# Attention mask added on VectorE by a fused add and maximum, with a new order of VectorE and ScalarE in each attention step, and row statistics by aggregation

## The chip, the cores and the metric

One core of one Trainium2 chip. The metric is the device time of one execution in microseconds; three runs of the kernel before stand in the table below, and one more was profiled.

## What is computed

A gated cross-attention block and a gated, quantised feed-forward block over 8 batches of 256 rows of 256 numbers, with 4 heads of 64. Cut to what matters:

```python
def reference(x, ctx_1024, mask_BxSxS2_bf1, g_xattn, g_ffn, Wq, Wkv, Wo, w_gate, w_up, w_down):
    def xattn(x, context, mask):
        q = heads(x @ Wq); k, v = heads(context @ Wkv)
        attn = einsum('bhnd,bhmd->bhnm', q, k) * SCALE
        attn = where(mask[:, None, :, :], attn, -inf)
        return merge(einsum('bhnm,bhmd->bhnd', softmax(attn), v)) @ Wo
    def ffn(x):                      # act_qdq: 16-bit fake quantisation by the tensor's largest magnitude
        x = act_qdq(x)
        up, gate = act_qdq(x @ lpbq(w_up).T), act_qdq(x @ lpbq(w_gate).T)
        gate = act_qdq(gate * fixed_u16(sigmoid(gate)))
        return act_qdq(gate * up) @ lpbq(w_down).T        # lpbq: 4-bit weights, one scale per block of 32
    x = x + tanh(g_xattn[0]) * xattn(layernorm(x), ctx_1024, mask_BxSxS2_bf1)
    return x + tanh(g_ffn[0]) * ffn(layernorm(x))
```

## The kernel before

The program of each engine is written out by hand, and each instruction that another engine needs raises a semaphore; the order of the work on an engine is the order in the text. Nine attention steps, u = 0 to 8, form a software pipeline over the batches. Step u projects batch u (transposes of context and normalised x, then key, query and value projections), scores batch u-1 (scores, softmax), and finishes batch u-2 (transposed probabilities times values, output projection, residual). Steps 0 and 1 lack the later parts, step 8 the projections. Behind them comes the feed-forward part, which the diff touches only in cutting one helper of POOL in three.

**TensorE** in step u (`step`, from L658): transposes of the probabilities of heads 0 and 1 (L671), of the context (L687), of heads 2 and 3, then scores of half 0 of the rows: two matmuls of an identity with the mask as numbers (L702) start the sums in PSUM, twelve matmuls with 64 rows each (L707) add the products in three passes (high times high, high times low, low times high). Then the transposes of x (L725), scores of half 1, probabilities times values (L738), and the key, query, output and value projections, all by `passes` (L653). The score places in PSUM, `s_ps`, are free for the next step when the exponentials have read them.

**VectorE** (`step`, from L1021): copy of the fourth head's transposed probabilities (L1060), low half of the context (L1038, as all low halves), statistics of the rows of the batch that was finished in the step before (L997), row maximum of half 0 straight from PSUM (`row_max_of`, L1043 and L1047), aggregation of the statistics (L1003, L1005), low half of the normalised x, row maximum of half 1, reciprocal of the row sums (L1052), low halves of output, key and query, the residual (L1095), the largest magnitude of the second normalisation (L1018). Work on the feed-forward weights is put in at named places: `weight_max` (L1104) at the end of steps 2, 3 and 4, `input_scales` at "sums" in step 4 and `down_scales` at "sums" in step 5, ahead of the low half of the output. Row statistics of the first normalisation (`row_stats`, L968 to L979) are eight small instructions for each of four parts of x.

**ScalarE** (`step`, from L443): copies of three transposed heads (L448), high halves of context and x, exponentials of half 0 (L464, from PSUM, the sum over the row taken beside them), high half of the output, exponentials of half 1, high half of the key, the two normalisations (L440, L432), values (L492). In steps 5 and 6 it also rounds weights by way of integers (L498, L504). In step 1 the key's copy stands between two pairs of exponentials (`keys_first`).

**POOL**: constants, the root of the variance by a power (`inverse_root`, L279), low halves of weights (`low_of`, L287), the mask as numbers (L292: 0 or -1e30), then in each step the roots of the second normalisation (L314 to L318), the division of the probabilities by their sums (`divide`, L307, two halves), and in steps 4 to 6 products with the weights (L327, L342). **SyncE** issues the loads; none is moved.

## Time and profile before

| | us |
|---|---|
| median of 3 runs (lowest, highest) | 280.98 (280.54, 281.22) |
| the profiled execution, its own time | 282.36 |
| its span, first to last instruction | 280.5 |
| busy: TensorE, VectorE, ScalarE, POOL | 252.8, 226.6, 190.2, 113.7 |
| attention steps 3 to 7 | 42.33 to 110.78 |

The profile is one execution on the chip. Its page gives busy shares; its views give the busy time of each engine in chosen windows, the chain of work that ended last, and the instructions of an engine in order of time. Engines that are idle but not waited for cost nothing, so the chain and the waits decide.

### The profile page before, as it was taken

The numbers are of one execution on the slowest core, as the hardware profiler recorded it, in microseconds if no ns is written. First come the engines' busy times: TensorE is split into PE (matmuls) and PEld (weight loads), VectorE is DVE, ScalarE is ACT, GpSimd is POOL, SyncE is SP. The second block draws the span as 40 slices with busy tenths as digits, with TensorE's granted clock in tenths as the row PEclk, the third lists the DMA queues.
The fourth block names the chain that finished last, engine by engine and source line by source line (L and its number), as shares of the span: only waits on it lengthen the run. The fifth ranks groups of instructions, "written<-read, shape, count | busy, mean of one in ns | idle before, by whom it ended". The sixth has DMA issues, their size and how long they took to land.

```text
span 280.5 us, 5071 instructions
## 1 busy us (share of the span) xinstructions
PE 252.8 (90%) x1874; PEld 178.3 (64%) x1874; DVE 226.6 (81%) x394; ACT 190.2 (68%) x340; POOL 113.7 (41%) x101
## 2 busy tenths in 40 slices
PE   5896999999999999986999999998985888979995
PEld 5875797969797979575755554443432333658884
DVE  3779798799896776787768554599999899999983
ACT  3455765867989967576256646999999991545730
POOL 4546061617779996102120740699602200001230
PEclk9798999999999999998899999999999999979999
DMA  6894101010100000000500000000000991001675
GB/s 235 247 358 174 41 0 40 0 37 0 37 1 1 1 0 0 0 2 20 207 2 0 0 0 0 4 0 1 0 0 7 200 209 35 0 0 11 76 100 118
DMA packets 10146, 15.18 MB, mean 54 GB/s; under 512 B 912, under 2 KB 6032, under 8 KB 10128
## 3 DMA queue, kind: packets, MB, share of 16 engines
q0 software_dynamic: 1728, 4.72, 10.2%
q1 hardware_dynamic: 7856, 9.44, 10.0%
q10 hardware_dynamic: 544, 0.79, 0.8%
q8 instruction: 10, 0.16, 0.2%
q14 instruction: 8, 0.07, 0.1%
HBM read 8.13 MB, written 3.67 MB: 42 GB/s over the span
## 4 chain that ended last, share of the span: by engine, by line
PE 52%; DVE 20%; ACT 18%; issue 6%; DMA 2%; POOL 1%; ACTq 0%; DVEq 0%
PE pair L653 21%; PE s_ps L653 14%; PE pair L671 4%; ACT xqT L593 4%; PE s_ps L707 3%; PE pair L738 3%; ACT u_sb L582 2%; ACT w_in L597 2%; ACT prob L464 2%; DVE smax L1043 2%; PE pair L643 2%; DMA wkv_sb<-in_L_xattn_Wkv 2%; DVE g_sb L1300 2%; PE s_ps L702 1%; PE pair L725 1%
## 5 line engine op out<-in xcount | busy, mean ns | idle before, releaser
L653 PE MATMUL s_ps<-xqT,w_in 128*128 128x512 f16 (+1 forms) x240 | 54.2, 379 | 1.5 <-ACT u_sb L582 1.4
L653 PEld LDWEIGHTS s_ps<-xqT,w_in 128*128 128x128 f16 (+1 forms) x240 | 22.9, 98 | 29.3 <-issue 3.4
L464 ACT ACTIVATE prob<-s_ps,neg_max 128x256 f32<-128x256 f32 x64 | 29.7, 489 | 5.9 <-DVE neg_max L1047 5.9
L307 POOL TENSOR_TENSOR prob<-prob,inv_sum 128x1024 f32<-128x1024 f32 x14 | 26.5, 1896 | 16.7 <-DVE inv_sum L1052 16.7
L648 PE MATMUL pair<-wdT,ident 128*128 128x512 f16 x116 | 26.2, 379 | 4.1 <-DVE row_max L1300 2.4
L371 POOL TENSOR_SCALAR gq<-g_sb,f_gate,ones 128x1024 int16<-128x1024 f32 x12 | 23.1, 1942 | 13.0 <-DVE f_gate L1243 13.0
L393 POOL DMA_DIRECT2D out_x<-w_in x6 | 5.2, 873 | 49.0 <-DVE w_in L1347 49.0
L648 PEld LDWEIGHTS pair<-wdT,ident 128*128 128x128 f16 x116 | 11.3, 99 | 17.8 <-DVE row_max L1300 3.4
L327 POOL TENSOR_TENSOR w_nat<-w_nat,blk 128x1536 f32<-128x1536 f32 x6 | 16.7, 2792 | 8.7 <-DVE xq L1212 8.5
L1043 DVE TENSOR_REDUCE smax<-s_ps 128x4 f32<-128x1024 f32 x16 | 19.5, 1220 | 0.6 <-PE s_ps L707 0.4
L653 PE MATMUL s_ps<-wdT,u_sb 128*128 128x256 f16 x144 | 17.9, 289 | 2.0 <-DVE u_sb L1340 2.0
L314 POOL TENSOR_TENSOR rstd<-var_eps,minus_half 128x2 f32<-128x2 f32 x8 | 5.6, 697 | 32.0 <-DVE var_eps L1005 32.0
L653 PEld LDWEIGHTS s_ps<-wdT,u_sb 128*128 128x128 f16 x144 | 14.7, 103 | 5.1 <-DVE u_sb L1340 2.3
L555 ACT ACTIVATE g_sb<-s_ps 128x512 f32<-128x512 f32 x16 | 9.5, 597 | 11.1 <-PE s_ps L653 10.9
L1221 DVE TENSOR_REDUCE chunk_max<-g_sb (+1 forms) x3 | 10.1, 3353 | 8.4 <-ACT g_sb L555 8.4
L707 PEld LDWEIGHTS s_ps<-kT,qT 64*128 64x128 f32 x192 | 12.4, 186 | 6.8 <-issue 6.8
L653 PE MATMUL pair<-wdT,u_sb 128*128 128x256 f16 x144 | 16.2, 273 | 0.1
L1266 DVE CUSTOM_DVE_ANT_0 g_sb<-uq 128x2048 f32<-128x2048 int16 x6 | 15.9, 2642 | 0.5 <-ACT uq L588 0.3
L653 PE MATMUL pair<-wkv,ctxT 128*128 128x256 f32 x96 | 13.6, 294 | 2.7 <-DVE kT L1038 2.7
L671 PE MATMUL pair<-ident,prob 128*128 128x128 f32 x112 | 15.7, 286 | 0.3 <-ACT probT L448 0.3
L707 PE MATMUL s_ps<-kT,qT 64*128 64x256 f32 x192 | 15.7, 296 | 0.0
L1261 DVE TENSOR_REDUCE row_max<-u_sb 128x1 f32<-128x2048 f32 x6 | 13.7, 2280 | 2.3 <-ACT u_sb L582 2.2
(183 smaller groups left out, 627.1 us busy)
## 6 DMA issues: line engine op xcount, KB each, us to landing
uq<-u_sb POOLq DMA_DIRECT2D x6, 512.0 KB, 9.3
ctx_sb<-in_ctx SPq DMA_DIRECT2D x8, 256.0 KB, 4.0
out_x<-x_all SPq DMA_DIRECT2D x8, 256.0 KB, 3.2
out_x<-w_in POOLq DMA_DIRECT2D x6, 256.0 KB, 4.1
x_all<-in_x SPq DMA_DIRECT2D x1, 1024.0 KB, 10.7
w_nat<-in_L_ffn_w_gate SPq DMA_DIRECT2D x1, 768.0 KB, 12.4
w_nat<-in_L_ffn_w_up SPq DMA_DIRECT2D x1, 768.0 KB, 14.5
w_nat<-in_L_ffn_w_down SPq DMA_DIRECT2D x1, 768.0 KB, 12.7
```

Of the source, the lines that this page charges most:

```text
L307: pool.tensor_tensor(prob[:, qt, :, :], prob[:, qt, :, :], inv_sum[:, qt * H:(qt + 1) * H].unsqueeze(2).to_broadcast([P, H, M]), ALU.mult) \
L327: return pool.tensor_tensor(w if out is None else blocks(out, m).rearrange("p (n k) -> p n k", k=BLOCK), w, number, ALU.mult)
L371: pool.tensor_scalar(gq[:, ft, cols], g_sb[:, ft, cols], f_gate[:, ft:ft + 1], ones[:, 0:1], ALU.mult, ALU.mult) \
L464: last = act.activation(prob[:, qt, h, :], s_ps[qt][:, h, :], ACT.Exp, bias=neg_max[:, qt, h:h + 1], scale=SCALE, accum_out=psum_row[:, k: ...
L593: act.activation(uq_abs[ft % len(uq_abs)], u_sb[:, ft, :], ACT.Abs, scale=f_up[:, ft:ft + 1]).then_inc(s["uq_abs_done"], 1)
L648: pe.matmul(bank[4], ident16[:, :], wdT[0][:, 0:TT, :].rearrange("p f n -> p (f n)"), start=True, stop=True)
L653: mm = pe.matmul(dst, w, r, start=start and n == 0, stop=n == len(pairs) - 1)
L671: mm = pe.transpose(pt_ps[h % 2][:, kt * S + qt * P:kt * S + (qt + 1) * P], prob[:, qt, place(h), kt * P:(kt + 1) * P], ident[:, :])
L707: mm = pe.matmul(s_ps[qt][:, place(h), :], qT[e][a:a + HD, hp, qt * P:(qt + 1) * P], kT[f][a:a + HD, hp, :], start=False, stop=n == len(PA ...
L1043: dve.tensor_reduce(smax[:, qt, 0:2, 0:2], s_ps[qt][:, :, :].rearrange("p (a b) m -> p a b m", a=2), AX.X, ALU.max) \
L1261: return dve.tensor_reduce(row_max[:, ft:ft + 1], u_sb[:, ft, :], AX.X, ALU.max, apply_absolute_value=True)
L1266: dve.tensor_tensor_reduce(g_sb[:, ft, :], gq_abs[ft % 2], rq[ft % 2], 1.0, 0.0, ALU.mult, ALU.max, top_in[:, 1, ft:ft + 1]) \
```

## The change

The mask matmuls leave TensorE. On VectorE, four instructions for each half add the mask to the scores of one head, write the sum to `prob` in SBUF and keep the row's maximum; the exponentials then read `prob` and write it in place. So the scores' PSUM is free when VectorE has read it. The score matmuls run pair of heads by pair of heads. The transposes of the first head wait for each half's division by itself.

On VectorE the two row maxima now stand on either side of the context's low half; the statistics of a finished batch are taken at the end of its own step; the key's low half goes ahead of the second reciprocal, and the two halves of each weight maximum and the scales are spread over steps 2 to 6. On ScalarE the key's copy stands between the pairs of exponentials in every step, the high halves of two weights are moved in steps 0 and 1, and the normalisation for step 2 goes to the end of step 1. `row_stats` becomes an aggregation for each row tile and one sum, with the minus sign taken by POOL, which also takes the roots of part 2 ahead of the first division, waits for VectorE's low half of the key weights before its own of the value weights, and has its weight parts cut over three steps. Warm-up matmuls: 34 in place of 30 at the start, none in place of 6 behind the context, 8 in place of 6 behind x.

```diff
-WARM_START, WARM_CONTEXT, WARM_FIRST, WARM_XQ, WARM_GATE = 30, 6, 6, 35, 16
+WARM_START, WARM_FIRST, WARM_XQ, WARM_GATE = 34, 8, 35, 16
+LOWEST = -3e38
...
@@ POOL
                 if n > 1:
+                    pool.tensor_tensor(minus_mean[:, part], mean_var_eps[:, part, 0], minus_one[:, part], ALU.mult).then_inc(s["minus_done"], 1)
+                    pool.wait_ge(s["minus_done"], n - 1)
                     pool.wait_ge(s["rstd_done"], n)
...
+            pool.wait_ge(s["minus_one_done"], 1)
             inverse_root(LN_PARTS[0], 1)
-            pool.wait_ge(s["minus_one_done"], 1)
+            pool.wait_ge(s["wk_lo"], 1)
             low_of("wkv_hi", 2, wkv_sb, wkv, slice(D, 2 * D), "wv_lo")
...
             low_of("wo_hi", 1, wo_sb, wo, slice(0, D), "wo_lo")
+            inverse_root(LN_PARTS[2], 3)
...
             divide(0)
-            inverse_root(LN_PARTS[2], 3)
             divide(1)
...
-                if u in (5, 6):
-                    weight_parts(u - 5)
+                if u == 5:
+                    weight_high(0)
+                    weight_relative(0)
+                if u == 6:
+                    weight_low(0)
+                    weight_high(1)
+                if u == 7:
+                    weight_relative(1)
+                    weight_low(1)
...
@@ ScalarE
-                        last = act.activation(prob[:, qt, h, :], s_ps[qt][:, h, :], ACT.Exp, bias=neg_max[:, qt, h:h + 1],
+                        last = act.activation(prob[:, qt, h, :], prob[:, qt, h, :], ACT.Exp, bias=neg_max[:, qt, h:h + 1],
                                               scale=SCALE, accum_out=psum_row[:, k:k + 1])
...
-                if project and keys_first:
+                if project and score:
                     exponentials(1, range(H // 2))
                     keys()
                     exponentials(1, range(H // 2, H))
...
-                    if u + 1 < B and u != 1:
+                    if u + 1 < B:
                         norm(u + 1)
...
-            step(0, 0, True, False, False, (None, lambda: high("wq", wq_sb, wq)))
-            step(1, 1, True, True, False, (None, lambda: high("wo", wo_sb, wo)), keys_first=True)
+            step(0, 0, True, False, False, (lambda: high("wq", wq_sb, wq),))
+            high("wo", wo_sb, wo)
+            step(1, 1, True, True, False)
...
-            step(2, 0, True, True, True, (None, lambda: norm(2)), normalise=False)
+            step(2, 0, True, True, True, normalise=False)
...
@@ TensorE
-                    for kt in range(KT):
-                        for qt in range(TT):
+                    for qt in range(TT):
+                        if h == 0:
+                            at_least(pe, "norm_done", TT * (u - 2) + qt + 1)
+                        for kt in range(KT):
...
-                if isinstance(u, int) and u == 0:
-                    keep_warm(WARM_CONTEXT)
...
-                    at_least(pe, "exp_done", TT * (u - 2) + qt + 1)
-                    for a in range(2):
-                        pe.matmul(s_ps[qt][:, 2 * a:2 * a + 2, :], ident_bf[:, :], mask_add[:, bass.ds(u - 1, 1), qt, :].to_broadcast([P, 2, M]),
-                                  start=True, stop=False)
-                    for n, (e, f) in enumerate(PASSES):
-                        for h in range(H):
-                            a, hp = (h % 2) * HD, h // 2
-                            mm = pe.matmul(s_ps[qt][:, place(h), :], qT[e][a:a + HD, hp, qt * P:(qt + 1) * P], kT[f][a:a + HD, hp, :],
-                                           start=False, stop=n == len(PASSES) - 1 and hp == H // 2 - 1)
+                    at_least(pe, "smax_done", 2 * (TT * (u - 2) + qt + 1))
+                    for hp in range(H // 2):
+                        for n, (e, f) in enumerate(PASSES):
+                            for half in range(2):
+                                a = half * HD
+                                mm = pe.matmul(s_ps[qt][:, place(2 * hp + half), :], qT[e][a:a + HD, hp, qt * P:(qt + 1) * P],
+                                               kT[f][a:a + HD, hp, :], start=n == 0, stop=n == len(PASSES) - 1)
                     mm.then_inc(s["s_ready"], 1)
...
-                if score and attend:
+                if score:
                     scores(1)
...
@@ VectorE
-            def row_stats(part):
...
+            def row_stats(k):
+
+                for j in range(LN_PARTS[k].start, LN_PARTS[k].stop):
+                    dve.bn_aggr(mean_var_eps[:, j, 0:2], stats[:, j, :]).then_inc(s["aggr_done"], 1)
+                dve.wait_ge(s["aggr_done"], LN_PARTS[k].stop)
+                dve.tensor_reduce(var_eps[:, LN_PARTS[k]], mean_var_eps[:, LN_PARTS[k], 1:3], AX.X, ALU.add).then_inc(s["var_done"], 1)
...
-                    dve.tensor_reduce(smax[:, qt, 0:2, 0:2], s_ps[qt][:, :, :].rearrange("p (a b) m -> p a b m", a=2), AX.X, ALU.max) \
-                        .then_inc(s["smax_done"], 1)
-                    at_least(dve, "smax_done", TT * (u - 1) + qt + 1)
+                    for hp in range(H // 2):
+                        for half in range(2):
+                            p = place(2 * hp + half)
+                            last_of_pair = dve.tensor_tensor_reduce(
+                                prob[:, qt, p, :], s_ps[qt][:, p, :], mask_add[:, bass.ds(u - 1, 1), qt, :].rearrange("p o m -> p (o m)"),
+                                1.0, LOWEST, ALU.add, ALU.max, smax[:, qt, p // 2, p % 2:p % 2 + 1])
+                        last_of_pair.then_inc(s["smax_done"], 1)
+                    at_least(dve, "smax_done", 2 * (TT * (u - 1) + qt + 1))
...
-                if score and not attend:
+                if score:
+                    at_least(dve, "mask_ready", 2 if attend else 1)
                     row_max_of(0)
                 if project:
                     low_part(ctxT, slot[1], "ctxT", u + 1)
-                place_for("context")
-                if attend and normalise:
-                    norm2_stats(u - 1, 1 - b)
-                if score and attend:
-                    row_max_of(0)
-                if attend and normalise:
-                    norm2_variance(u - 1, 1 - b)
+                if score:
+                    row_max_of(1)
                 if project:
                     low_part(lnT, slot[0], "lnT", u + 1)
                 place_for("inputs")
                 if score:
-                    row_max_of(1)
                     inverse_sum(0)
...
+                    if not last:
+                        norm2_stats(u, b)
+                        norm2_variance(u, b)
                 place_for("end")
...
-            step(0, 0, True, False, False, {"context": (lambda: low("wq", wq_sb, wq, "wq_lo"),), "inputs": (lambda: stats_of(1),),
-                                            "queries": (lambda: then(load_stats(2)),)})
-            step(1, 1, True, True, False, {"sums": (lambda: row_stats(LN_PARTS[2]),), "queries": (lambda: then(load_stats(3)),)}, keys_first=True)
+            step(0, 0, True, False, False, {"inputs": (lambda: low("wq", wq_sb, wq, "wq_lo"), lambda: stats_of(1)), "queries": (lambda: stats_of(2),)})
+            step(1, 1, True, True, False, {"queries": (lambda: stats_of(3),)})
             dve.wait_ge(s["tanh_done"], 1)
-            step(2, 0, True, True, True, {"sums": (lambda: row_stats(LN_PARTS[3]),), "end": (lambda: weight_max(0),)}, normalise=False)
-            step(3, 1, True, True, True, {"end": (lambda: weight_max(1),)})
-            step(4, 0, True, True, True, {"sums": (input_scales,), "end": (lambda: weight_max(2),)})
-            step(5, 1, True, True, True, {"sums": (down_scales,)})
-            for u in range(6, B):
-                step(u, u % 2, True, True, True)
+            step(2, 0, True, True, True, {"end": (lambda: weight_max(0, 0), lambda: weight_max(0, 1))}, normalise=False)
+            step(3, 1, True, True, True, {"sums": (lambda: weight_max(1, 0),), "end": (lambda: weight_max(1, 1),)})
+            step(4, 0, True, True, True, {"sums": (input_scales,), "end": (lambda: weight_max(2, 0),)})
+            step(5, 1, True, True, True, {"sums": (lambda: weight_max(2, 1),)})
+            step(6, 0, True, True, True, {"sums": (down_scales,)})
+            step(7, 1, True, True, True)
```

## Rows read from the trace of the kernel before

**Rows 1.** Busy time by windows, attention step 7: engines' busy us (instructions), clock, DMA.
```profile
97.20:110.60 13.40, 13.40 (x118) 11.26 (x117) 10.05 (x22) 8.97 (x26) 12.67 (x8) 1.00 0.00 0
```

**Rows 2.** Chain that ended last: start us, us, engine, tile, line; steps 3 to 7.
```profile
42.33 0.87 PE pair L671 x8
...
55.75 0.87 PE pair L671 x8
...
97.35 0.87 PE pair L671 x8
98.22 0.53 PE pair L687 x4
98.75 0.91 PE pair L671 x8
99.67 0.43 PE s_ps L702 x2
100.10 0.91 PE s_ps L707 x12
101.01 0.58 PE pair L725 x4
...
102.94 1.88 PE pair L738 x16
104.81 5.97 PE pair L653 x48
```

**Rows 3.** Instructions in order of time, step 5: start us, us, engine, line, operation.
```profile
78.17 1.90 POOL L307 TENSOR_TENSOR prob<-prob,inv_sum 128x1024 f32<-128x1024 f32 x1 [0.94 <-DVE inv_sum L1052]
...
78.94 1.18 DVE L1115 TENSOR_TENSOR blk<-blk,inv_rows 128x48 f32<-128x48 f32 x1
...
80.78 0.62 PE L653 MATMUL pair<-wo,outT 128*128 128x256 f32 x3 [0.45 <-DVE outT L1038]
```

**Rows 4.** Instructions in order of time, step 1: VectorE and TensorE.
```profile
22.49 1.76 DVE L975 TENSOR_SCALAR mean<-ln_t 128x4 f32<-128x4 f32 x1
...
25.32 2.41 PE L653 MATMUL pair<-wkv,ctxT 128*128 128x256 f32 x12 [2.73 <-DVE kT L1038]
```

**Rows 5.** Busy time by windows at the start, columns as in the first group.
```profile
5.00:9.00 4.00, 2.23 (x22) 1.85 (x21) 3.61 (x13) 2.27 (x4) 1.99 (x2) 0.99 1.12 343
9.00:12.00 3.00, 3.00 (x19) 2.96 (x17) 2.65 (x12) 0.60 (x1) 1.08 (x1) 0.50 0.90 300
```

**Rows 6.** One line's instructions: the first normalisation, durations in ns (shortest, median, longest).
```profile
L1031 DVE TENSOR_SCALAR xn<-x_all,mean,rstd x2: 402/881/1360, 6.8 to 8.0; 128x256 f32<-128x256 f32 x2
```

**Rows 7.** VectorE's instructions in order of time, step 7.
```profile
100.34 0.69 DVE L1038 TENSOR_TENSOR ctxT<-pair,ctxT 128x512 fp32r<-128x512 f32 x1
100.95 0.74 DVE L997 BATCH_NORM_STATS2 stats<-x_all 128x6 f32<-128x256 f32 x2
101.73 1.23 DVE L1043 TENSOR_REDUCE smax<-s_ps 128x4 f32<-128x1024 f32 x1
102.99 0.16 DVE L1047 TENSOR_SCALAR neg_max<-smax 128x6 f32<-128x6 f32 x1
103.06 0.24 DVE L1003 BATCH_NORM_AGGREGATE mean_var_eps<-stats 128x2 f32<-128x6 f32 x2
```

**Rows 8.** VectorE's fused two-operand instruction in the feed-forward part, in order of time.
```profile
184.03 2.81 DVE L1266 CUSTOM_DVE_ANT_0 g_sb<-uq 128x2048 f32<-128x2048 int16 x1 [0.32 <-ACT uq L588]
...
221.56 2.28 DVE L1300 CUSTOM_DVE_ANT_0 g_sb<-hq_abs,xqT 128x2048 f32<-128x2048 int16 x1
223.77 0.08 DVE L1300 DVE_READ_ACCUMULATOR2_ANT row_max<- 128x1 f32 x1
223.77 2.29 DVE L1300 CUSTOM_DVE_ANT_0 g_sb<-hq_abs,xqT 128x2048 f32<-128x2048 int16 x1
```

**Rows 9.** ScalarE's instructions in order of time, step 7: exponentials, then the output's high half.
```profile
103.18 0.47 ACT L464 ACTIVATE prob<-s_ps,neg_max 128x256 f32<-128x256 f32 x1 [0.96 <-DVE neg_max L1047]
...
105.00 0.61 ACT L473 ACTIVATE outT<-pair 128x512 fp32r<-128x512 f32 x1
```

More of the change, by code:

```diff
@@ L88, in build @@
         stats = sb("stats", [P, NT, 6], f32)
-        ln_t = sb("ln_t", [P, 4, NT], f32)
-        mean = sb("mean", [P, NT], f32)
+        mean_var_eps = sb("mean_var_eps", [P, NT, 3], f32)
         var_eps = sb("var_eps", [P, NT], f32)
@@ L101, in build @@
         minus_mean2 = [sb(f"minus_mean2_{k}", [P, TT], f32) for k in range(2)]
-        minus_one = sb("minus_one", [P, TT], f32)
+        minus_one = sb("minus_one", [P, NT], f32)
         shift2 = [sb(f"shift2_{k}", [P, TT], f32) for k in range(2)]
@@ L266, in _ @@
             pool.memset(minus_one[:, :], -1.0).then_inc(s["minus_one_done"], 1)
-            for a in mean_var_eps2:
+            for a in [mean_var_eps] + mean_var_eps2:
                 pool.memset(a[:, :, 2:3], LN_EPS).then_inc(s["eps_done"], 1)
@@ L332, in weight_product, with weight_high @@
                 weight_times(None, m, 2).then_inc(s["w_prod"], 1)
-            def weight_parts(m):
+            def weight_high(m):
                 pool.wait_ge(s["w_scaled"], 1 + m // 2)
@@ L338, in weight_parts, with weight_relative, weight_low @@
                 weight_times(w16[0], m, 3).then_inc(s["w16_hi"], 1)
+            def weight_relative(m):
                 pool.wait_ge(s["w16_hi"], m + 1)
                 weight_times(None, m, 3).then_inc(s["w_rel"], 1)
+            def weight_low(m):
                 pool.wait_ge(s["w_rel"], m + 1)
@@ L363, in _ @@
             weight_product(2)
-            weight_parts(2)
+            weight_high(2)
+            weight_relative(2)
+            weight_low(2)
             pool.wait_ge(s["g_scaled"], 1)
@@ L441, in norm2, with step @@
                         .then_inc(s["xn2_done"], 1)
-            def step(u, first, project, score, attend, between=(), keys_first=False, normalise=True):
+            def step(u, first, project, score, attend, between=(), normalise=True):
                 if attend:
@@ L452, in step @@
                     for f in between[1:2]:
-                        f()
+                        if f:
+                            f()
                     at_least(act, "tx_ready", u + 1)
@@ L476, in keys @@
                     act.activation(flat(kT[0]), slot[1], ACT.Copy).then_inc(s["kT_hi"], 1)
-                if project and keys_first:
+                for f in between[2:3]:
+                    f()
+                if project and score:
                     exponentials(1, range(H // 2))
@@ L483, in step @@
                     exponentials(1)
-                if project and not keys_first:
+                elif project:
                     keys()
@@ L717, in step @@
                     context_transposes()
-                    scores(1)
                 if project:
@@ L966, in then @@
                 dve.wait_ge(s["dve_step"], steps[0])
-            def row_stats(part):
-                me, mo, ve, vo = (stats[:, part, k] for k in (1, 4, 2, 5))
-                a, b, c, d = (ln_t[:, k, part] for k in range(4))
-                dve.tensor_tensor(a, me, mo, ALU.add)
-                dve.tensor_tensor(b, me, mo, ALU.subtract)
-                then(dve.tensor_tensor(c, ve, vo, ALU.add))
-                dve.tensor_scalar(mean[:, part], a, 0.5, None, ALU.mult)
-                dve.tensor_scalar(minus_mean[:, part], a, -0.5, None, ALU.mult)
-                dve.tensor_tensor(d, b, b, ALU.mult)
-                then(dve.tensor_scalar(c, c, 1.0 / D, LN_EPS, ALU.mult, ALU.add))
-                dve.scalar_tensor_tensor(var_eps[:, part], d, 0.25, c, ALU.mult, ALU.add).then_inc(s["var_done"], 1)
+            def row_stats(k):
[3 more added lines that the diff above has]
+                dve.tensor_reduce(var_eps[:, LN_PARTS[k]], mean_var_eps[:, LN_PARTS[k], 1:3], AX.X, ALU.add).then_inc(s["var_done"], 1)
             def load_stats(k):
@@ L1019, in norm2_max, with step @@
                                   apply_absolute_value=True).then_inc(s["xmax_done"], 1)
-            def step(u, b, project, score, attend, besides={}, normalise=True, last=False, keys_first=False):
+            def step(u, b, project, score, attend, besides={}, normalise=True, last=False):
                 def place_for(name):
@@ L1080, in step @@
                     low_part(outT, pv_ps, "outT", u - 1)
-                if project and keys_first:
+                if project:
                     low_part(kT, slot[1], "kT", u + 1)
@@ L1085, in step @@
                 if project:
-                    if not keys_first:
-                        low_part(kT, slot[1], "kT", u + 1)
                     at_least(dve, "q_ready", u + 1)
@@ L1098, in step, with weight_max @@
                         norm2_max(u - 1)
+                    if not last:
+                        norm2_stats(u, b)
+                        norm2_variance(u, b)
                 place_for("end")
-            def weight_max(m):
+            def weight_max(m, half):
                 dve.wait_ge(s[("wg_in", "wu_in", "wd_in")[m]], 16)
-                dve.tensor_reduce(blk[:, 0, m, :], w_nat[:, m, :, :], AX.X, ALU.max, apply_absolute_value=True).then_inc(s["w_max_done"], 1)
+                ns = slice(half * (WB // 2), (half + 1) * (WB // 2))
+                dve.tensor_reduce(blk[:, 0, m, ns], w_nat[:, m, ns, :], AX.X, ALU.max, apply_absolute_value=True).then_inc(s["w_max_done"], 1)
             def weight_scales(ms, a, n, part):
@@ L1122, in down_scales @@
                 weight_scales(slice(2, 3), CT, DB, slice(2 * FT, 2 * FT + CT))
-            dve.wait_ge(s["eps_done"], 3)
+            dve.wait_ge(s["eps_done"], 4)
             def stats_of(k):
                 then(load_stats(k))
-                row_stats(LN_PARTS[k])
+                row_stats(k)
             def row_d_matrices():
```

10 lines of the change are left out of this document (4 added, 6 removed).

## The prediction, made before the changed kernel ran

> **What bounds the kernel now.** I read the busy time by windows first. In attention step 7 TensorE is busy 13.40 of 13.40 us at the full granted clock, VectorE 10.05, ScalarE 8.97 [rows 1]: a regular step is TensorE's. Then the chain of waits, for where a step begins (the eight probability transposes) and what fills it [rows 2]. Steps 3 and 7 last 13.42 us each (42.33 to 55.75, and 97.35 to 110.78); steps 4 to 6 take 41.60 together, 1.34 more than three of these. Step 7 adds up to: transposes of probabilities 0.87 + 0.91, of context 0.53, of x 0.58, two score groups of 0.91, each behind 0.43 of mask matmuls, probabilities times values 1.88, four projections 5.97; in all 13.42. The mask costs 0.86 of it.
>
> Where that goes is in the timelines. In step 5 the block scales of the weights stand on VectorE ahead of the low half of the attention output; their last product (L1115) waits until POOL's division ends, and TensorE's output projection starts 0.45 us late by the trace's count [rows 3]; step 4 has the same with the input scales. In step 1 the same happens to a four-element statistic: L975 takes 1.76 us beside POOL's division, the key's low half follows it, and TensorE idles 2.73 us before the value projection, which then takes 2.41 us [rows 4]. At the start TensorE is busy 2.23 of the 4 us before 9, and from 9 to 12 its granted clock is 0.50, which is 1.2 GHz [rows 5]; it waits for the first normalised rows, whose second instruction takes 1360 ns, the first 402 [rows 6].
>
> **Parts of the change.** *Mask matmuls out:* 2 x 0.43 = 0.86 us per step where TensorE sets the pace; my regular step is 13.42 - 0.86 = 12.56 [rows 2]. The new order of the 12 score matmuls keeps their number and shape; I cost it at nothing, as the projections of the same rows already add pass after pass into one place at 5.97 / 48 = 0.124 us each.
>
> *Row maxima on VectorE:* one reduction over 1024 columns goes from its start to the next instruction's in 1.26 us (101.73 to 102.99), about 1024 / 0.96 = 1.07 plus 0.19 [rows 7]. Four fused adds with maximum over 256 columns take its place. The trace has that instruction at 2048 columns: 2.21 us to the next, with the accumulator read inside it [rows 8], so 0.08 beyond its columns; at 256 columns 0.267 + 0.08 = 0.35, four 1.40, and with the same wait for its own result 1.52. That is +0.26 per half, sixteen halves. Bounds: 0.35 below; above, the 2.81 us that one took beside POOL [rows 8] give 0.43 by scale. I take 0.35: these read one operand from PSUM and one from SBUF, like the context's low half, which keeps its 0.61 us pitch beside a busy POOL [rows 1, 7].
>
> The Trainium skill speaks against this part: VectorE: DVE Perf Modes, in the section on the TRN2 errata, says a fixed latency is paid per instruction, so that many small tiles pay it each time. As an estimate, its fixed 151 cycles fully exposed would make 0.42 us of each of the eight. The row has 0.08; the first rival is that result.
>
> *Statistics moved:* the rows' statistics (0.78 us for two, 0.24 for their aggregation, with a small sum behind it some 0.35 [rows 7]) leave the place ahead of the row maximum for the end of the step, where VectorE waits for the next transposes (it is busy 10.05 of 13.40 [rows 1]); no cost while it is back before them.
>
> *A regular step, times from its start.* VectorE: fourth transpose's copy 2.5 to 3.1; scores of half 0 end at 0.87 + 0.53 + 0.91 + 0.91 = 3.22, the row maximum runs 3.4 to 4.9, context low to 5.6, second maximum to 7.1, normalised rows' low half started at 7.15 and seen by TensorE 0.73 later, 7.9 (that lag is a low half's start to the matmul that waited on it). TensorE reaches the query projection at 3.22 + 0.58 + 0.91 + 1.88 + 1.49 = 8.1. It fits with 0.2 to spare, the thinnest cover here: each 0.01 us on the fused instruction takes 0.08 of it. ScalarE: four exponentials in 1.82 [rows 9], first half 5.1 to 6.9, output 7.4, two more to 8.3, keys 8.75, the rest to 9.65. The second reciprocal is at 9.8, POOL's division (1.90 [rows 3]) ends at 12.0, wanted at 12.8. That the exponentials now read SBUF I cost at 0 to 0.03 each; this cover absorbs it.
>
> *Steps 3 to 7.* Step 3 takes half a weight maximum (0.9) ahead of the output's low half: that is at 9.4, the projection at 9.6; no wait, 12.56. Step 4 has the input scales: reciprocal sum at 7.85, POOL's division 8.05 to 9.95, L1115 until then, output low to 10.6, output projection at 10.7 in place of 9.6: 13.65. In step 5 ScalarE rounds weights as before and its exponentials start at 6.4, not 5.1; with half a weight maximum the output's low half is at 10.0: 13.15. Step 6 now has rounding and down scales together, as step 5 has today [rows 3]; nothing in that chain gets shorter, so 14.15, a loss of 0.7 against 13.42. Step 7: 12.56. Sum 66.1 against 68.45: -2.4. So of 5 x 0.86 = 4.3 that leaves TensorE, 1.9 goes to VectorE's scales. POOL now has two weight parts in a step, not three: 12.67 busy [rows 1] less two divisions of 1.9 and some 1.1 of roots leaves 7.8 for three, so two take 5.3 and end, from 12.0 on, near 5 in the next step, ahead of the division at 8.
>
> *Start, steps 0 to 2.* Aggregation makes the first variance 0.4 earlier; POOL's subtraction now waits for VectorE's, so both normalisations should take 2 x 0.37 from 6.75 on and end near 7.5, not 8.44 [rows 6]. With less idle time (0.84 us between 6.2 and 9 in place of 1.8) I expect the clock to hold, and the first key projection at 1.5 us and not 2.7. Behind that the walk is VectorE's: query ready at 13.5, statistics and aggregation of the four rows of part 2 (1.4 + 0.5) to 15.4, row maxima to 16.9 and 19.1, normalised low half 19.8, keys 21.5, value projection 21.6 to 23.1 (before, 25.32 to 27.73 [rows 4]). L975's 1.76 is gone; late next is the division of half 1, at 23.9. Step 2 starts there; statistics of part 3 with eight aggregations (3.7) delay its fourth copy to 26.9; maxima 29.0 and 31.2, query projection 32.0, step 3 at 36.5. If the clock does fall once, 37.4. I take 37.0, between the two, against 42.33 [rows 2]: -5.3.
>
> *Step 8:* its first maximum needs neither mask nor statistics ahead of it and starts 0.55 earlier (the mask, and statistics that stood ahead of it) but lasts 0.26 more; the exponentials that set the tail come 0.3 earlier: -0.3. Behind it nothing changes. The 4 and 2 added warm-up matmuls (0.11 each) lie in waits for data; without that cover 0.7.
>
> Sum: -5.3 - 2.4 - 0.3 = -8.0. The profiled execution took 282.36 (span 280.5 and 1.86 around it), so 274.4 in its time; it lies 1.4 over the median of 280.98, and there the forecast is 273.0.
>
> **Rivals.** (1) *The fused instruction costs more than its columns and 0.08.* At 0.44 the normalised low half is 8 x 0.09 = 0.7 late: 0.5 past the cover in steps 3 and 7, 0.7 in the steps where VectorE leads anyway (1, 2, 4 to 6), half of that in step 8, together 4.9: 277.9. For: eight starts in place of two, PSUM as source. Against: the spacing in [rows 8]. (2) *The start's gain is lost.* If POOL still gets between the two normalisations [rows 6], the x transposes start at 8.7, the clock falls as before, step 3 starts at 38.8 and the sum is -6.2: 274.8. Beside it stands the Trainium skill, SBUF — State Buffer, Who interferes with whom: an exclusive lock goes to whoever issues first and is held for the whole instruction. By that rule the second normalisation has it if it starts at 7.1, ahead of POOL's 6.9 plus its issue; the 402 and 1360 ns are such a lock. (3) *Slower: the fused instruction is shut out while POOL works.* One of its kind took 2.81 us beside POOL and 2.28 without [rows 8], and L975 and L1115 stood still for a whole division [rows 3, 4]. The first maximum of a step, at 3.4, would then wait for the weight part that POOL now runs until about 5: 1.6 later, 1.4 past the cover, in steps 5 to 8, 5.6 in all; in step 1 it waits from 15.4 for POOL's subtraction and roots until 17.7, 2.3, and in step 2 about 1 for the last root: 8.9 lost of 8.0 gained, 281.9. The gain is gone once all four of steps 5 to 8 and the start are hit. Against it: these take one operand from PSUM, and low halves do so at an even pitch while POOL works [rows 1, 7]; the shut-out ones read SBUF alone. (4) *The mask is hidden anyway:* every step is paced by VectorE's scales and ScalarE's rounding, steps 3 to 7 gain nothing and only the start and the tail pay, -5.6: 275.4. Against it stands TensorE's full busy time in step 7 [rows 1].
>
> **How the numbers follow.** Forecast as walked, with small misses, 271 to 275: 0.5. (1) 0.2, (2) and (4) together 0.16, (3) 0.06, a better start than walked (clock at full throughout, 269 to 271) 0.08. Range 270 to 278.5, which leaves out rival (3), the worst of (1) and the best of the start. About 0.3% is what a measurement of this kernel tells from no change. Faster 0.88, within 0.05, slower 0.07.
>
> **What would show it.** Fused instructions 0.35 us apart and row maxima 1.5 long; steps 3 and 7 near 12.6, 4 near 13.65, 6 near 14.15 with L1115 under POOL's division; step 3 starting near 37; the two normalisations at about 400 ns each and the clock at 1.00 from 9 to 12. Wrong it would be if the query projection waits for the normalised low half in each step, or if VectorE's statistics at a step's end run past the next transposes.

## The result, and the profile after

The changed kernel took 278.21 us (median of four runs, 276.41 to 279.89) beside 281.10 for the kernel before in the same comparison: ratio 0.9888, 95% interval 0.9848 to 0.9929. Measured again later (e0 below), it took 276.68 beside 281.18, ratio 0.9839 (0.98 to 0.9878). One of its six runs there, 279.73, was in a slower state of the chip at a lower granted clock, and that ratio leaves it out. The ten runs of the changed kernel together have a median of 277.5. So it is faster by some 3 to 4.5 us. The forecast was 273.0; its gain of 8.0 was nearly three times the 2.9 of the first comparison and not quite twice the 4.5 of the second.

The chain that ended last in the changed kernel (start us, us, engine, tile, line), beside [rows 2]. Line numbers are each kernel's own; line 871 of the kernel before is 886 here, the first warm-up of the feed-forward part.

```profile
6.79 1.61 DVE xn L1040 x2
8.45 1.12 PE pair L740 x4
...
24.04 1.91 POOL prob L311
...
38.50 0.87 PE pair L693 x8
...
51.05 0.87 PE pair L693 x8
...
64.81 0.87 PE pair L693 x8
...
78.14 0.88 PE pair L693 x6
...
92.27 0.87 PE pair L693 x8
...
104.86 0.60 ACT v_sb L511
...
115.01 2.56 PE pair L673 x12
...
127.67 0.37 PE pair L886
```

Step 3 starts at 38.50, not 37.0; steps 3, 4, 5, 6 and 7 take 12.55, 13.76, 13.33, 14.13 and 12.59 us, all within 0.2 of the walk. From the end of step 7 to the feed-forward part it is 22.81, where the kernel before took 21.43.

VectorE in step 7, in order of time, beside [rows 7, 8]:

```profile
95.65 0.42 DVE L1055 CUSTOM_DVE_ANT_0 prob<-s_ps,mask_add 128x256 f32<-128x256 f32 x1 [0.33 <-PE s_ps L724]
96.00 0.08 DVE L1055 DVE_READ_ACCUMULATOR2_ANT smax<- 128x1 f32 x1
96.00 0.42 DVE L1055 CUSTOM_DVE_ANT_0 prob<-s_ps,mask_add 128x256 f32<-128x256 f32 x1
...
97.15 0.16 DVE L1061 TENSOR_SCALAR neg_max<-smax 128x6 f32<-128x6 f32 x1
...
99.39 0.68 DVE L1047 TENSOR_TENSOR lnT<-pair,lnT 128x512 fp32r<-128x512 f32 x1
```

The fused instructions stand 0.345 us apart (95.65, 96.00, 96.34), and a row maximum takes 1.50 (95.65 to 97.15). The normalised low half starts 7.12 after the step's start (walk: 7.15).

Busy time by windows (columns as in [rows 1, 5]): step 7, the start, and step 8.

```profile
92.27:104.86 12.59, 12.59 (x115) 10.98 (x113) 9.94 (x35) 9.26 (x26) 10.40 (x8) 1.00 0.00 0
9.00:12.00 3.00, 3.00 (x20) 2.94 (x19) 1.77 (x4) 1.12 (x2) 1.05 (x1) 1.00 0.82 265
...
111.00:114.00 3.00, 1.25 (x16) 1.11 (x17) 2.35 (x6) 3.00 (x12) 0.49 (x3) 1.00 0.00 0
114.00:117.00 3.00, 3.00 (x18) 3.00 (x16) 1.45 (x3) 2.86 (x7) 0.00 (x0) 0.53 0.02 5
```

Step 7 is still TensorE's, full at 1.00. The clock record holds from 9 to 12. In step 8 TensorE is busy 1.25 of 3 us from 111 on, and then its clock is at 0.53 for 3 us: the output projection takes 2.56 on the chain.

The account needs a second pair of traces, those of e0 (changed) and e9 (before) below:

| us | forecast | first traces | e0 against e9 |
|---|---|---|---|
| start of step 3 | -5.3 | 42.33 to 38.50: -3.83 | 40.89 to 37.31: -3.58 |
| steps 3 to 7 | -2.4 | 68.47 to 66.36: -2.11 | 68.46 to 66.36: -2.10 |
| end of step 7 to feed-forward | -0.3 | 21.43 to 22.81: +1.38 | 21.42 to 21.45: +0.03 |
| feed-forward to the end | 0 | +0.26 | +0.25 |
| sum (span) | -8.0 | 280.5 to 276.2: -4.3 | 279.0 to 273.6: -5.4 |

### The profile page after: what moved, and what is told of

It is laid out like the page before. It is cut to its first block, busy times and chain, and to the rows that moved or that the text cites. A ratio compares the mean times of both kernels' runs of the same rounds, so it can differ in the third digit from the quotient of the medians.

```text
span 276.2 us, 5111 instructions
## 1 busy us (share of the span) xinstructions
PE 246.8 (89%) x1842; PEld 176.5 (64%) x1842; DVE 226.0 (82%) x497; ACT 192.6 (70%) x340; POOL 114.2 (41%) x105
## 4 chain that ended last, share of the span: by engine, by line
PE 48%; DVE 21%; ACT 19%; issue 6%; POOL 3%; DMA 2%; ACTq 0%; DVEq 0%; POOLq 0%
PE pair L673 19%; PE s_ps L673 14%; ACT xqT L613 4%; PE pair L693 4%; ACT prob L481 3%; PE s_ps L724 3%; DVE prob L1055 3%; POOL prob L311 2%; ACT u_sb L602 2%; ACT w_in L617 2%; PE pair L753 2%; PE pair L663 2%; DMA wkv_sb<-in_L_xattn_Wkv 2%; DVE g_sb L1310 2%; ACT uq L608 1%
## 5 line engine op out<-in xcount | busy, mean ns | idle before, releaser
L481 ACT ACTIVATE prob<-prob,neg_max 128x256 f32<-128x256 f32 x64 | 31.8, 501 | 6.0 <-DVE neg_max L1061 6.0
L1055 DVE CUSTOM_DVE_ANT_0 prob<-s_ps,mask_add 128x256 f32<-128x256 f32 x64 | 23.2, 419 | 1.7 <-PE s_ps L724 1.6
L673 PE MATMUL pair<-wo,outT 128*128 128x256 f32 x96 | 14.5, 305 | 3.4 <-DVE outT L1047 2.5
L1276 DVE CUSTOM_DVE_ANT_0 g_sb<-uq 128x2048 f32<-128x2048 int16 x6 | 15.9, 2646 | 0.4 <-ACT uq L608 0.3
L673 PEld LDWEIGHTS pair<-wo,outT 128*128 128x128 f32 x96 | 13.2, 208 | 4.3 <-DVE outT L1047 3.1
L673 PE MATMUL pair<-ctxT,wkv 128*128 128x256 f32 x96 | 14.3, 301 | 1.2 <-DVE ctxT L1047 1.2
```

The lines of the kernel that those rows point to most:

```text
L481: last = act.activation(prob[:, qt, h, :], prob[:, qt, h, :], ACT.Exp, bias=neg_max[:, qt, h:h + 1], scale=SCALE, accum_out=psum_row[:, k: ...
L673: mm = pe.matmul(dst, w, r, start=start and n == 0, stop=n == len(pairs) - 1)
L1055: last_of_pair = dve.tensor_tensor_reduce(prob[:, qt, p, :], s_ps[qt][:, p, :], mask_add[:, bass.ds(u - 1, 1), qt, :].rearrange("p o m -> ...
L1276: dve.tensor_tensor_reduce(g_sb[:, ft, :], gq_abs[ft % 2], rq[ft % 2], 1.0, 0.0, ALU.mult, ALU.max, top_in[:, 1, ft:ft + 1]) \
```

## The experiments

Each edit is against the changed kernel unless it says otherwise. Numbers after a time are its lowest and highest run.

**e1: matmuls of no use in step 8's two waits.**

```diff
+            def fill(n):
+                for _ in range(n):
+                    pe.matmul(bank[7], ident_bf[:, :], mask_add[:, 0:1, 0, :].to_broadcast([P, 2, M]), start=True, stop=True)
...
+                pe.wait_ge(s["v_done"], B)
+                fill(6)
...
-                pe.wait_ge(s["v_done"], B)
+                fill(3)
```

> The changed kernel with nine extra matmuls (512 columns, 16-bit, 0.21 us each at the full clock) in step 8: six behind probabilities times values, where TensorE stood idle 1.38 us, three behind the first weight transposes, where it stood idle 0.72. They write a PSUM place that nobody reads. Theory A, the tail was lost to TensorE's clock: the granted clock fell to 0.50 at 114 us behind these two idle times, and the output projection took 2.91 us in place of 1.67; busy, it should keep 1.00, the projection take about 1.7, and step 8 up to the first maximum over all partitions take 21.4 and not 22.8 us: about 1.4 us less than the changed kernel. Theory B, the tail is paced by VectorE and ScalarE (fused maxima, exponentials from SBUF at 0.49 us each): the clock does not matter, no change within 0.3.

Measured: 276.23 (275.94 to 276.68), ratio 0.9835 (0.9797 to 0.9873). No fall in step 8; the output projection takes 1.44. It looked like a success until e0 ran: the unaltered kernel reaches 276.68 by itself. The two can't be told apart.

**e2: POOL's first low half waits for both normalisations.**

```diff
-            pool.wait_ge(s["wk_lo"], 1)
+            pool.wait_ge(s["xn_ready"], 1)
```

> The changed kernel, but POOL's low half of the value weights waits for the first normalised rows in place of VectorE's low half of the key weights. Theory A, the start's gain was lost because POOL still got between the two normalisations (409 and 1357 ns): both take about 400, the x transposes start at 7.6 and not 8.45, and step 3 starts 0.8 to 1.1 us earlier than 38.5. Theory B, TensorE's cold clock or the loads set the start: the normalisations shorten, step 3 still starts within 0.3 of 38.5.

Measured: 275.99 (274.84 to 277.27), ratio 0.9838 (0.9785 to 0.9891); step 3 at 37.15. VectorE in order of time:

```profile
6.53 0.73 DVE L1040 TENSOR_SCALAR xn<-x_all,mean_var_eps,rstd 128x256 f32<-128x256 f32 x2
...
9.45 1.37 DVE L999 TENSOR_TENSOR wq<-wq_sb,wq 128x512 fp32r<-128x512 f32 x1
10.74 0.74 DVE L993 BATCH_NORM_STATS2 stats<-x_all 128x6 f32<-128x256 f32 x2
```

The two normalisations now take 0.73 together, not 1.68. But the low half of the query weights, 0.69 before, now takes 1.37, beside POOL's mask numbers (9.23 to 10.27): the same collision, one place on. Step 3 starts 1.35 before the 38.50 of the first trace, but against e0's 37.31 the edit is worth 0.16.

**e3: the scales behind the query's low half in steps 4 and 6, not ahead of the output's.**

```diff
-            step(4, 0, True, True, True, {"sums": (input_scales,), "end": (lambda: weight_max(2, 0),)})
+            step(4, 0, True, True, True, {"queries": (input_scales,), "end": (lambda: weight_max(2, 0),)})
...
-            step(6, 0, True, True, True, {"sums": (down_scales,)})
+            step(6, 0, True, True, True, {"queries": (down_scales,)})
```

> The changed kernel with both scale computations moved from ahead of the low half of the output to behind the low half of the query, in steps 4 and 6. Theory A, VectorE's scales (the last product shut out while POOL divides) are what keeps steps 4 and 6 at 13.76 and 14.13: they come to 12.6 to 12.9 and 12.8 to 13.0, together 2.0 to 2.4 us less. Theory B, ScalarE's rounding and POOL's divisions pace these steps, or the scales then hold up the next step's copy: less than 0.8 us.

Measured: 277.70 (277.43 to 279.01), ratio 0.9879 (0.9843 to 0.9916). The chain that ended last, from the load on:

```profile
17.77 9.62 DMA ctx_sb<-in_ctx
27.44 0.66 PE pair L708 x4
...
39.20 0.87 PE pair L693 x8
...
51.77 0.87 PE pair L693 x8
...
78.98 0.88 PE pair L693 x6
...
93.01 2.32 DVE blk L1126
...
107.31 0.60 ACT v_sb L511
```

Steps 4 and 5 together last 27.21 (changed kernel: 27.09), steps 6 and 7 28.33 (26.72). Step by step, theory A holds where the scales stood and fails one step on: step 4 comes to about 12.6 (13.76 before the edit) and step 6 to 13.3 (14.13), but step 5 takes 14.6 (13.33) and step 7 15.1 (12.59). The wait moves. In step 4 POOL's weight part starts only behind the scales, at 65.63, and ScalarE's rounding (68.51) and the exponentials (71.85) of step 5 come behind it. In step 6 the last product of the scales (L1126) takes 2.32 us in its new place, beside POOL's weight part, where it took 1.18 beside the division, and now the residual and the next copy stand behind it. So the edit gains nothing in 4 and 5 and costs 1.6 in 6 and 7. And the chain shows something that I hadn't thought of: the context of step 2 lands at 27.4, and TensorE waits 1.82 us for it.

**e4: e1, e2 and e3 in one.**

> All three edits together: filled idle time in step 8, POOL's subtraction behind the normalised rows, scales behind the query. If the three losses are separate they add: 1.4 + 0.9 + 2.2 = 4.5 us under the changed kernel, about 273.7. If one takes the place of another (the clock falls elsewhere, the division waits), clearly less than 3 us.

Measured: 278.79 (277.13 to 280.14), ratio 0.991 (0.9876 to 0.9945). Steps 6 and 7 take 28.34 as in e3; the context is 0.68 late. The edits don't add up: 273.7 was the sum, and all three together are slower than e1 or e2 alone in the same comparison.

**e0: the changed kernel again.**

> The changed kernel again, unaltered, to see how its time goes with the granted clock. Theory A: the 1.4 us that step 8 and the way to the feed-forward part took more came from one fall of the clock to 0.50 near 114 us, which comes in some executions and not in others, as two kernels of the first job had the same idle TensorE in step 8 without it (output projection 1.4 us in place of 2.9). So the executions should spread over some 275 to 280 us, lower where the mean clock is higher, and if the profile has no fall near 114 us, step 8 to the quantised rows is 1.4 us shorter. Rival: the loss in step 8 is there in every execution, and the times lie within 0.5 us of 278.

Measured: 276.68 (275.44 to 279.73). The chain of its profiled execution, which was its best:

```profile
8.38 0.67 PE pair L740 x4
...
11.13 1.68 PE pair L673 x12
...
37.31 0.87 PE pair L693 x8
...
103.67 0.60 ACT v_sb L511
...
113.47 1.42 PE pair L673 x12
...
125.12 0.43 PE pair L886
```

Against the first trace of the same kernel, x's transposes take 0.67 in place of 1.12 and step 3 starts 1.19 earlier; the output projection takes 1.42 in place of 2.56. The windows have the clock at 1.00 from 111 to 120. So the 1.4 in step 8 comes in some executions, as theory A had it, and so does 1.2 in the start.

**e5: mask matmuls put back, their sums overwritten by the scores.**

```diff
+                    for a in range(2):
+                        pe.matmul(s_ps[qt][:, 2 * a:2 * a + 2, :], ident_bf[:, :], mask_add[:, bass.ds(u - 1, 1), qt, :].to_broadcast([P, 2, M]),
+                                  start=True, stop=True)
                     for hp in range(H // 2):
```

> The changed kernel with the mask matmuls put back ahead of each score group, where the scores overwrite them: the work of TensorE without its use; VectorE still adds the mask. Theory A (TensorE sets the pace of steps 3 and 7, VectorE's and POOL's scales that of steps 4 to 6): steps 3 and 7 last 0.86 us longer (13.4 in place of 12.55), steps 4 to 6 together 0 to 0.9 longer, so steps 3 to 7 take about 68.3 in place of 66.4, and the whole kernel 1.5 to 2.5 us more than the changed kernel of this job. Rival (the mask matmuls lay beside other work): no step changes by more than 0.2, and the time stays.

Measured: 280.46 (279.68 to 282.67), ratio 0.999 (0.9944 to 1.0036): the whole gain over the kernel before is gone. Its chain:

```profile
39.30 0.87 PE pair L693 x8
...
52.70 0.87 PE pair L693 x8
...
66.89 0.87 PE pair L693 x8
...
80.29 0.88 PE pair L693 x8
...
94.56 0.87 PE pair L693 x8
...
108.02 0.60 ACT v_sb L511
```

Against e0 the five steps are longer by 0.84, 0.44, 0.07, 0.14 and 0.87, together 2.36: theory A to 0.02 in steps 3 and 7. Rival (4) of the prediction, a mask hidden anyway, falls. The time is 3.8 over e0's where 1.5 to 2.5 was expected: in the trace step 3 starts 1.99 later as well (39.30 for 37.31), 1.04 of it a wait for the context.

**e6: the kernel before with the mask alone on VectorE** (mask matmuls out, exponentials from what it wrote), in the old orders.

```diff
-                    dve.tensor_reduce(smax[:, qt, 0:2, 0:2], s_ps[qt][:, :, :].rearrange("p (a b) m -> p a b m", a=2), AX.X, ALU.max) \
-                        .then_inc(s["smax_done"], 1)
+                    for p in range(H):
+                        ins = dve.tensor_tensor_reduce(
+                            prob[:, qt, p, :], s_ps[qt][:, p, :], mask_add[:, bass.ds(u - 1, 1), qt, :].rearrange("p o m -> p (o m)"),
+                            1.0, LOWEST, ALU.add, ALU.max, smax[:, qt, p // 2, p % 2:p % 2 + 1])
+                    ins.then_inc(s["smax_done"], 1)
```

> The kernel before with the mask alone moved to VectorE (fused add and maximum, exponentials from what it wrote), and nothing of the new orders, of the aggregation or of POOL's split. Theory A: without the new order the row maxima, 0.26 us longer each, and the statistics ahead of them put the normalised rows' and keys' low halves later, so that of the 0.86 us that leaves TensorE in a regular step 0.3 or less comes back, and the start (step 3 at 42.3 us) gains nothing: 280 to 282 us. Rival: the gain in the steps is the mask's own: steps 3 and 7 at 12.6 us, steps 3 to 7 shorter by 2, total 278.5 to 279.

Measured: 284.19 (282.93 to 285.15), ratio 1.0107 (1.0065 to 1.015): slower than the kernel before. TensorE in step 7, in order of time:

```profile
107.47 1.64 PE L654 MATMUL pair<-wo,outT 128*128 128x256 f32 x12
109.93 1.69 PE L654 MATMUL pair<-wkv,ctxT 128*128 128x256 f32 x12 [0.82 <-DVE kT L1036]
111.46 1.03 PE L672 MATMUL pair<-ident,prob 128*128 128x128 f32 x8
```

Steps 3 to 7 start at 41.73, 55.35, 69.88, 84.36 and 98.00, and step 7 ends at 111.66: 69.93 in all, 1.46 more than before. Theory A was right in kind and too mild. In step 7 the statistics still stand ahead of the first maximum, the exponentials start 6.08 after the step's start (5.07 in the changed kernel), and the value projection waits 0.82 us for the key's low half. What leaves TensorE comes back as that wait: moved by itself, the mask does not pay. Which of the other parts of the change it needs, the orders of VectorE and ScalarE, the aggregation or POOL's split, no run separates.

**e7: e1 and e2 together.**

> The changed kernel with both edits that paid alone: POOL's first low half behind the first normalisations, and nine matmuls of no use in the two waits of step 8. Theory A (the edits touch different stages, and each execution loses about 1.3 us for each fall of the clock that is left): step 3 starts at 37.15, step 8 at 103.5, no fall near 114 us, median 274 to 275.5. Rival (the step 8 fall was chance and the matmuls do nothing): as the first edit alone, 276.

Measured: 276.78 (275.82 to 279.89), ratio 0.9872 (0.9824 to 0.992). Theory A fell. The context is 0.93 late, so step 3 starts at 38.27, and the gain of e2 is hidden behind a load. Beside the 276.68 of e0, from the same comparison, the two edits show no gain.

**e8: the context loads of steps 2 and 3 ahead of two weight loads.**

```diff
             load_w(0, w_gate, "wg_in")
-            load_w(1, w_up, "wu_in")
-            load_w(2, w_down, "wd_in")
-            with sp.Fori(1, B // 2) as i:
+            for b in range(2):
+                at_least(sp, "tc_ready", b + 1)
+                sp.dma_start(ctx_sb[b][:, :, :], ctx_view[:, 2 + b, :, :]).then_inc(ctx_in_done[b], 16)
+                load_w(1 + b, (w_up, w_down)[b], ("wu_in", "wd_in")[b])
+            with sp.Fori(2, B // 2) as i:
```

> The changed kernel with the context loads of steps 2 and 3 issued ahead of the weight loads they stood behind (the second and third weight load of the feed-forward part go out after them). Theory A: step 2 now wants its context near 25 us, earlier than the kernel before (29.4), and in half of the executions the load, issued at 16 to 18 us and about 9.7 us on its way, lands only at 26.5 to 27.4; with it early, step 2 never waits for it, step 3 starts at 37.2 to 37.4 (38.5 at most where TensorE is slow at the start), and the median is 0.5 to 1 us lower than the unaltered kernel's 276.7 to 277.5, with the spread of the executions narrower. Rival: the spread is the clock's alone, and median and spread stay (within 0.3 us).

Measured: 276.33 (275.47 to 277.91), ratio 0.9841 (0.981 to 0.9873). No wait for the context, step 3 at 37.21, as theory A has it; but the median is 0.35 under e0's, which these runs can't tell from nothing. Its trace has the fall in step 8 (clock 0.59 from 112 to 115, output projection 2.35).

**e9 and e10: two more traces of the kernel before, unaltered.**

> The kernel before, unaltered, for a second trace. Theory A: in the execution that the prediction was read from, the clock fell to 0.50 twice in steps 0 to 2 (from 9 and from 26 us), and most of what the prediction counted as gain from the clock there belongs to that execution and not to the kernel: in an execution without the two falls, step 3 starts at 40 to 41 us in place of 42.33 and the time is 279.5 to 280. Rival: the falls come in every execution at the same places, and step 3 starts at 42.2 to 42.4.

> A third trace of the kernel before. Theory A: where the clock falls differs from the two other traces, and the start of step 3 goes with it, by 0.8 to 1.3 us for each fall in steps 0 to 2. Rival: the same start within 0.2 us.

Measured: 280.87 and 280.88. Busy time by windows of e9, beside [rows 5]:

```profile
9.00:12.00 3.00, 3.00 (x30) 3.00 (x29) 2.71 (x13) 1.20 (x2) 1.08 (x1) 1.00 0.83 277
24.00:27.00 3.00, 3.00 (x17) 3.00 (x18) 2.96 (x8) 0.61 (x2) 2.92 (x3) 0.58 0.04 13
```

No fall at 9: the first key projection takes 1.68 (2.86 in the trace of [rows 5]), and step 3 starts at 40.89 in e9, 40.85 in e10, not 42.33. The time of 279.5 to 280 did not come; it was meant for an execution without either fall. The fall near 25 is in all three traces, and in none of the ten traces of the changed kernel and its variants, where the clock is at 1.00 from 24 to 30. So of the two falls one belongs to the kernel and one to the execution, 1.44 us, nearly the whole 1.4 by which that execution lay over its median.

**e11: e8, e2, and POOL's first mask numbers behind the query weights' low half.**

```diff
+            pool.wait_ge(s["wq_lo"], 1)
             mask_numbers(slice(0, 2))
```

> The changed kernel with the early context loads, POOL's first low half behind the first normalisations, and POOL's first mask numbers behind VectorE's low half of the query weights (which took 1.38 us beside them in place of 0.69). Theory A: both normalisations at about 0.4 us, first x transposes at 7.3, low half of the query weights at 0.69, first query projection near 10.2, step 3 at 36.3 to 36.6, median 274.5 to 275.5. Rival (the start is held by something else, such as the arrival of the rows of part 2 or the divisions): step 3 at 37.2 as with the first of these edits alone, median 276.

Measured: 274.44 (274.33 to 275.49), ratio 0.9779 (0.9751 to 0.9807): faster than the kernel before, and four of its five runs lie under every run of the changed kernel. Its chain:

```profile
6.69 0.66 DVE xn L1043 x2
7.39 0.86 PE pair L743 x4
...
8.70 3.34 PE pair L676 x24
...
24.02 0.87 PE pair L696 x6
...
36.53 0.87 PE pair L696 x8
...
102.88 0.60 ACT v_sb L514
```

Theory A holds: step 3 at 36.53, 0.68 before e8's, and the key and query projections run through, 3.34 for 24 matmuls; the median is 0.06 under its 274.5 to 275.5.

## Why the prediction was right and wrong

**Fused instruction: right.** 0.345 apart where 0.35 was taken, row maxima 1.50 for 1.52. Rivals (1) and (3) fall: these instructions keep their pitch from 95.65 on while POOL is at a weight part (94.77 to 97.55). The estimate from VectorE: DVE Perf Modes, section on the TRN2 errata, of the Trainium skill (0.42 for each) is how long each one lasts in the trace, but the next starts 0.345 after it: consecutive ones overlap by 0.075, and it is the spacing that the row maximum pays.

**Steps 3 to 7: right** with -2.1 for -2.4, each step within 0.2, and in the main by the reason given: e5 shows the mask's 0.86 in steps 3 and 7, e6 that the mask alone does not bring it. Step 6 was foreseen to lose 0.7 and did; the scales stand on the chain there as walked, and TensorE's output projection at 89.14 waited 1.38. What the walk did not say is that this loss can't be had back by moving the scales: e3 shows the wait of steps 4 and 6 come back in 5 and 7.

**Start: the step that failed, twice over.** First its size. The forecast put step 3 at 37.0, 5.3 before the 42.33 of the one trace read, and so counted the fall at 9 in that trace as a gain ("I expect the clock to hold"); e9 and e10 have no such fall, and it cost 1.44. Then the last line of the sum took off the 1.4 by which that execution lay over its median. That 1.4 was the same fall: it was counted once as a gain and once as a base. Counted once, the forecast is 274.4. Against e9 the forecast start of 37.0 would be -3.9, and -3.58 came. How those 3.58 divide among the new orders, the aggregation and the clock that no longer falls near 25 is not shown.

Second, its mechanism: the two normalisations did not take 0.37 each. Rival (2)'s collision came: 409 and 1357 ns, x's transposes at 8.45. The prediction had read [rows 6] the wrong way round: in the kernel before it is the first normalisation that takes 1360 ns (6.75 to 8.11) and the second, from 8.0 on, 402. POOL, first in the kernel before, then in the first trace of the changed kernel:

```profile
6.70 1.27 POOL L287 TENSOR_TENSOR wkv<-wkv_sb,wkv 128x512 fp32r<-128x512 f32 x1
...
6.87 1.37 POOL L289 TENSOR_TENSOR wkv<-wkv_sb,wkv 128x512 fp32r<-128x512 f32 x1 [0.66 <-DVE wkv L999]
```

Before, POOL's subtraction started 0.05 ahead of the pair and held up the first normalisation. The wait that the change puts ahead of it moved it by only 0.17, behind the start of the first normalisation (6.71) and ahead of the second (7.0): it ran from 6.87 to 8.24, over the second, and the pair lasts 1.68 as it lasted 1.69. SBUF — State Buffer, Who interferes with whom, of the Trainium skill, has the lock go to whoever issues first; both traces agree. The prediction knew the rule and had POOL's issue behind the second normalisation, where it came ahead. Of rival (2) the collision came, and the recorded clock did not fall with it; nor did it in e9 and e10, where the pair takes as long. Its price without a fall is small: with this collision and the next one gone and the context early, e11 gains 0.68 over e8, and step 3 starts at 36.53, where the walk had 36.5 before a fall was allowed for.

**What the prediction did not name: the context load of step 2.** "Late next is the division of half 1" was half the truth. In the three traces of the kernel before, TensorE takes it at 27.6 to 29.2 us and never waits; the change wants it near 25.5. With the old order of loads it is issued behind three weight loads, in the changed kernel at 15.9 to 17.8 us, and it is 9.6 to 9.7 on its way in the four traces whose chain goes through it. In five of the eight traces with the old order of loads TensorE waited for it, 0.2 to 1.82 us. So part of a faster start ran into a load that had been hidden.

**Step 8: the gain of 0.3 did not come.** It became 0.0 (e0) or a loss of 1.4 (first trace, e8). The 0.0 can be followed in e9 and e0, from the first exponentials on their chains (e9, then e0):

```profile
114.54 1.94 ACT prob L464 x8
...
108.71 2.08 ACT prob L481 x8
```

They start 5.19 us into the step in e9 and 5.04 in e0, 0.15 earlier and not 0.3. But exponentials that read `prob` are further apart (below), and no cover absorbs that in the last step: ScalarE gets from the first of the eight to its next copy in 4.22 in e9 and 4.42 in e0, so that copy starts 9.41 and 9.46 into the step. The gain is gone there. The prediction had costed this reading at 0 to 0.03 each and left it out of step 8.

The 1.4 is a fall of the clock. Without mask matmuls TensorE is done with probabilities times values earlier, and then idles 1.39 until the exponentials of half 0 are done (0.23 in e9), and 0.72 once more. In two of six traces with that longer gap its clock then fell, in none of three with e1's matmuls. That the gap sets it off is likely, and not shown: six and three are too few, and the medians of e1 and e7 don't show a gain.

By the account, 273.0 misses the median of ten, 277.5, by 4.5: 1.4 is the fall counted twice; 1.2 is what the terms came short between e9 and e0 (5.4 for 6.6), some 0.3 each in the start, steps 3 to 7 and step 8, and 0.25 in the feed-forward part, where the cause is open; the rest, 1.9, is about what the median lies over e0's best run (275.44), whose trace has no late context, no slow TensorE at the start and no fall in step 8. That these three make up the 1.9 is likely, and not shown: most of the ten runs left no trace.

## To carry to other kernels

Before the gain of a stage is added up, look at a second execution of the kernel before: a fall of the clock that only one trace has is neither a gain of the change nor, a second time, a correction to the median. Where work leaves the engine that sets the pace, see that the chain behind the engine that takes it does not start later (here the exponentials, 6.08 into the step with the mask moved alone, 5.07 with the whole change); moved alone, it can cost more than it frees. And for each stage that starts earlier, list the loads it needs with the time at which each landed before.

## What was not expected of the hardware

- In the first trace of the changed kernel four x transposes took 1.12 us and the first key projection 2.38, where e0 has 0.67 and 1.67, though the granted clock is recorded as 1.00 from 6 to 12 in both; e1's trace shows the same (1.12 and 2.48). Before, 2.86 went with a recorded 0.50. Why is open.
- Exponentials that read SBUF are 0.50 us apart (97.34 to 99.33 for four) where those from PSUM took 0.455 [rows 9]: 0.045 more for each, where 0 to 0.03 was expected.
- The issue of the second weight load held SyncE's queue for 3.50 to 5.18 us in two executions of the changed kernel (e0 and the first trace), and the context load behind it went out at 15.88 and 17.62.
